# Moving the output rows of a deformable 3x3 convolution down by one, so that half of them read the sample tile in place

**Profiler page.** How to read it: one execution, slowest core, us unless ns; L and a number is a source line. 1 busy time by engine, 2 the same in 40 slices (tenths; PEclk the granted TensorE clock), 3 DMA queues, 4 the chain that set the end, 5 groups by cost and what they waited for, 6 DMA issues and landing times.

```text
span 4812.7 us, 94838 instructions
## 1 busy us (share of the span) xinstructions
PE 4568.1 (95%) x27996; PEld 2124.6 (44%) x27996; DVE 4509.8 (94%) x3628; ACT 3510.1 (73%) x4638; POOL 1451.4 (30%) x491
## 2 busy tenths in 40 slices
PE   4999999999999999999999999999999999999998
PEld 2444444444444444444444444444444444444444
DVE  7999999999999999999999999999999999999997
ACT  7788767776677766777667776677766777677774
POOL 2223332223322232222332223222233222332223
PEclk9999999999999999999999999999999999999999
DMA  7999889888798888888888888889878888788887
GB/s 241 241 250 247 231 205 239 233 237 211 203 238 230 232 211 210 235 230 235 206 211 233 231 229 208 214 229 242 231 201 215 233 236 234 191 226 231 234 235 188
DMA packets 678175, 1084.88 MB, mean 225 GB/s; under 512 B 118208, under 2 KB 562592, under 8 KB 677792
## 3 DMA queue, kind: packets, MB, share of 16 engines
q1 hardware_dynamic: 636320, 929.92, 75.7%
q10 hardware_dynamic: 41472, 151.01, 9.9%
HBM read 625.91 MB, written 150.99 MB: 161 GB/s over the span
## 4 chain that ended last, share of the span: by engine, by line
PE 57%; SPq 17%; issue 13%; DVE 5%; DMA 3%; ACT 2%; POOL 1%; DVEq 0%; POOLq 0%
PE p_off L557 37%; PE p_out L557 20%; SPq L243 7%; DMA samp_dn<-samp 3%; SPq L304 3%; DVE near L742 1%; SPq L292 1%; SPq L294 1%; SPq L287 1%; SPq L293 1%; SPq L286 1%; ACT shift L503 1%; DVE samp L719 1%; ACT p_off L508 1%; SPq L285 1%
## 5 line engine op out<-in xcount | busy, mean ns | idle before, releaser
L557 PE MATMUL p_off<-ring,wt 128*64 128x384 f32 x18432 | 3062.0, 488 | 29.2 <-issue 24.0
L376 POOL TENSOR_TENSOR near<-ring,near 128x1544 f32<-128x1544 f32 x384 | 1339.0, 3487 | 3282.2 <-DVE near L756 3281.7
L557 PEld LDWEIGHTS p_off<-ring,wt 128*64 128x64 f32 x18432 | 1403.3, 137 | 1612.6 <-issue 1456.6
L557 PE MATMUL p_out<-samp_up,wt 128*64 128x384 f32 x4608 | 1596.6, 497 | 142.2 <-DMA samp_dn<-samp 120.1
L557 PE MATMUL p_out<-samp_dn,wt 128*64 128x384 f32 x4608 | 1598.4, 497 | 0.0
L503 ACT ACTIVATE shift<-p_off,bias 128x768 f32<-128x768 f32 x768 | 688.1, 896 | 1140.2 <-PE p_off L557 1135.7
L732 DVE COPY_PREDICATED near<-p_off,ring 128x2292 f32<-128x2292 uint32 x384 | 1063.4, 2769 | 213.2 <-ACT p_off L508 196.8
L557 PEld LDWEIGHTS p_out<-samp_up,wt 128*64 128x64 f32 x4608 | 628.0, 139 | 986.4 <-issue 896.7
L432 ACT ACTIVATE near<-ring 128x2304 f32<-128x2304 f32 x385 | 814.4, 2115 | 1.1 <-DVEq L678 1.1
L508 ACT ACTIVATE p_off<-p_off,bias 128x768 f32<-128x768 f32 x768 | 672.2, 875 | 24.9
L751 DVE TENSOR_TENSOR near<-near,ring 128x1544 f32<-128x1544 f32 x384 | 679.8, 1770 | 0.1
(11 more groups left out here) (47 smaller groups left out, 545.7 us busy)
## 6 DMA issues: line engine op xcount, KB each, us to landing
ring<-in_x SPq DMA_DIRECT2D x3079, 144.0 KB, 3.3
out<-res SPq DMA_DIRECT2D x1536, 96.0 KB, 3.6
stat_in<-in_x ACTq DMA_DIRECT2D x288, 512.0 KB, 4.9
samp_up<-samp SPq DMA_DIRECT2D x384, 289.5 KB, 3.0
samp_dn<-samp SPq DMA_DIRECT2D x384, 289.5 KB, 3.0
samp_up<-samp SPq DMA_DIRECT2D x760, 48.2 KB, 2.8
samp_dn<-samp SPq DMA_DIRECT2D x760, 48.2 KB, 3.1
ring<-in_x SPq DMA_DIRECT2D x36, 512.0 KB, 4.8
```

Source lines behind the costliest of these rows:

```text
L376: nc.gpsimd.tensor_tensor(pair, base, pair, ALU.add).then_inc(v_xlerp, 1)
L557: mm = nc.tensor.matmul(dst[half * HALF:(half + 1) * HALF, g, 0:W], wt[:, conv_no, dx, :], src[:, g, dx:dx + W], start=(dx == 0), stop=(dx ...
```

**Starting point.**

- time, median of 3: 4825.73 us (4825.3 to 4831.91)
- profiled execution: 4814.81 us, span 4812.7 us
- PE busy: 4568.1 us (95%)
- DVE busy: 4509.8 us (94%)
- ACT busy: 3510.1 us (73%)
- POOL busy: 1451.4 us (30%)
- DMA queue 1 (SyncE's): 929.92 MB, 75.7% of 16 engines
- mean granted clock of TensorE: 0.986

**Computes.**

```
def _L0_conv_ref(x, w_off, b_off, w_dcn, b_dcn):
    off = (sigmoid(conv2d(x, w_off, b_off, 1)) - 0.5) * 2.0
    ...                      # ix, iy: own pixel minus offset, reflected at the border
    sampled = v00*(1-wy)*(1-wx) + v01*(1-wy)*wx + v10*wy*(1-wx) + v11*wy*wx
    return conv2d(sampled, w_dcn, b_dcn, 1)

def _gn(v, G=16, eps=1e-5): ...    # mean and variance of groups of 2 channels

x = x + _L0_conv_ref(_gn(x), w_off, b_off, w_dcn, b_dcn)
```

**Patch.** A step's output rows are now one further down than its sample rows. Their upper half then needs just the four rows that stand in `samp`, which TensorE reads in place; the lower half needs `samp_low`, the samples shifted by two rows. It is filled by one transfer of 64 partitions from the same tile (`own_low`) and one or two of 64 partitions that bring the next rows (`next_low`), the first row group of the next step among them. The top row of each image falls outside this, and gets three matmuls, one VectorE operation and a store of its own; the sample tile is now held until TensorE has read it.

```
         samp = sb("samp", [P, NU, G, WP])
-        samp_up = sb("samp_up", [P, NU, G, WP])
-        samp_dn = sb("samp_dn", [P, NU, G, WP])
+
+        samp_low = sb("samp_low", [P, NU, G, WP])
+
+        samp_top = sb("samp_top", [P, WP])
         res = sb("res", [P, NO, G, W])
+        res_top = sb("res_top", [C, W])
...
-        ROWS_IN, MOVED, LAST, STORED = QR * G * 16, 5 * 16, 16, QR * 16
+        ROWS_IN, STORED = QR * G * 16, QR * 16
+
+        OWN_LOW, NEXT_LOW = 16, [32 if k == 0 else 16 for k in range(NU)]
...
                 hold(sp, "sp", samp_done, n + 1 + CREDIT)
                 hold(sp, "sp", out_mm, n - LAG + 1 + CREDIT)
-                a, z = u % NU, (u - 1) % NU
-                if s != 0:
-                    sp.dma_start(samp_dn[P - C:P, z, G - 1], samp[0:C, a, 0]).then_inc(dn_last[z], 16)
-                sp.dma_start(samp_up[C:P, a], samp[0:P - C, a]).then_inc(moved[a], 16)
-                sp.dma_start(samp_up[0:C, a, 1:G], samp[P - C:P, a, 0:G - 1]).then_inc(moved[a], 16)
-
+                a = u % NU
+                if a != 0:
+                    in_order = samp_low.rearrange("p n g w -> p (n g) w")
+                    sp.dma_start(in_order[HALF:P, a * G - 1:a * G + G - 1], samp[0:HALF, a]).then_inc(next_low[a], 16)
+                else:
+                    if s == 0:
+                        sp.sem_inc(next_low[a], 16)
+                    else:
+                        sp.dma_start(samp_low[HALF:P, NU - 1, G - 1], samp[0:HALF, a, 0]).then_inc(next_low[a], 16)
+                    sp.dma_start(samp_low[HALF:P, a, 0:G - 1], samp[0:HALF, a, 1:G]).then_inc(next_low[a], 16)
+                sp.dma_start(samp_low[0:HALF, a], samp[HALF:P, a]).then_inc(own_low[a], 16)
                 if s == 0:
-                    sp.wait_ge(fills, b * FILLS + ROW_ABOVE)
-                above = beyond[0:C, :] if s == 0 else samp[P - C:P, z, G - 1]
-                sp.dma_start(samp_up[0:C, a, 0], above).then_inc(moved[a], 16)
-                sp.dma_start(samp_dn[0:P - C, a], samp[C:P, a]).then_inc(moved[a], 16)
-                sp.dma_start(samp_dn[P - C:P, a, 0:G - 1], samp[0:C, a, 1:G]).then_inc(moved[a], 16)
+                    sp.dma_start(samp_top[C:P], samp[0:P - C, a, 0]).then_inc(top_in, 16)
                 if s == STEPS - 1:
-                    sp.wait_ge(fills, b * FILLS + SAMPLES_BELOW)
-                    sp.dma_start(samp_dn[P - C:P, a, G - 1], beyond[P - C:P, :]).then_inc(dn_last[a], 16)
-
-
-            def store(n, b, row0, u):
+                    hold(sp, "sp", fills, b * FILLS + SAMPLES_BELOW)
+                    sp.dma_start(samp_low[HALF:P, a, G - 1], beyond[HALF:P, :]).then_inc(below_in, 16)
+
+
+            def store(n, b, row0, u, first, last):
                 hold(sp, "sp", out_done, n + 1 + CREDIT)
                 for r in range(QR):
-                    sp.dma_start(own_rows(out, b, row0 + r), res[r * C:(r + 1) * C, u % NO]).then_inc(stored[u % NO], 16)
+                    rows = G - 1 if last and r == QR - 1 else G
+                    sp.dma_start(own_rows(out, b, row0 + r + 1, rows),
+                                 res[r * C:(r + 1) * C, u % NO, 0:rows]).then_inc(stored[u % NO], 16)
+                if first:
+                    hold(sp, "sp", top_done, b + 1)
+                    sp.dma_start(own_rows(out, b, 0, 1), res_top.rearrange("p (g w) -> p g w", g=1)).then_inc(top_stored, 16)
...
-            for t in (samp_up, samp_dn, samp):
-                nc.gpsimd.memset(t[:], 0.0).then_inc(tiles_ready, 1)
...
+                if s == STEPS - 3:
+
+                    pool.wait_ge(out_done, n - 3 + CREDIT)
+                    pool.wait_ge(v_xlerp, n)
+                    lay_row(ring[:, NX - 1, DOWN, G - 1, 1:W + 1], QR - 1, b * FILLS + SAMPLES_BELOW)
+                    pool.wait_ge(fills, b * FILLS + ROW_BELOW)
                 x_lerp(n, u)
...
-            def output(b, i, u):
+            def output(b, i, u, last):
                 n, a = b * STEPS + i * U + u, u % NU
-                pe.wait_ge(moved[a], (uses(b, i, u, NU) + 1) * MOVED)
-                pe.wait_ge(dn_last[a], (uses(b, i, u, NU) + 1) * LAST)
+                pe.wait_ge(own_low[a], (uses(b, i, u, NU) + 1) * OWN_LOW)
+                pe.wait_ge(next_low[a], (uses(b, i, u, NU) + 1) * NEXT_LOW[a])
+                if last is not None:
+                    pe.wait_ge(below_in, last * 16)
+                else:
+                    pe.wait_ge(next_low[(a + 1) % NU], (uses(b, i, u + 1, NU) + 1) * NEXT_LOW[(a + 1) % NU])
                 pe.wait_ge(out_done, n + CREDIT)
-                conv(p_out, OUTC, samp_up[:, a], samp_dn[:, a]).then_inc(out_mm, 1)
+                conv(p_out, OUTC, samp[:, a], samp_low[:, a]).then_inc(out_mm, 1)
+
+            def first_row(b, fresh):
+                pe.wait_ge(top_in, (b + 1) * 16)
+                pe.wait_ge(fills, b * FILLS + ROW_ABOVE)
+                if not fresh:
+                    pe.wait_ge(top_done, b)
+                for dx in range(KW):
+                    mm = nc.tensor.matmul(p_top[0:HALF, 0:W], wt[:, OUTC, dx, :], samp_top[:, dx:dx + W],
+                                          start=(dx == 0), stop=(dx == KW - 1))
+                mm.then_inc(top_mm, 1)
...
+                if s == LAG:
+                    first_row(b, fresh)
                 if not (fresh and s < LAG):
-                    output(b, i, u - LAG)
+                    output(b, i, u - LAG, b if s == LAG - 1 else None)
...
-                                               ring[:, u % NX, MID, :, 1:W + 1],
+                                               ring[:, u % NX, DOWN, :, 1:W + 1],
...
+            def first_result(b, fresh):
+
+                dve.wait_ge(top_mm, b + 1)
+                if not fresh:
+                    dve.wait_ge(top_stored, b * 16)
+                nc.vector.scalar_tensor_tensor(res_top[:, :], p_top[0:C, 0:W], bias[0:C, 2:3], ring[0:C, 0, MID, 0, 1:W + 1],
+                                               ALU.add, ALU.add).then_inc(top_done, 1)
...
-                dve.wait_ge(moved[z], (uses(b, i, u - 3, NU) + 1) * MOVED)
-                dve.wait_ge(moved[(z + 1) % NU], (uses(b, i, u - 2, NU) + 1) * MOVED)
-                dve.wait_ge(dn_last[(z - 1) % NU], (uses(b, i, u - 4, NU) + 1) * LAST)
+                dve.wait_ge(out_mm, n - NU + 1 + CREDIT)
                 dve.wait_ge(v_yprod, n + 1)
                 nc.vector.tensor_tensor(line(samp[:, z]), line(near[:, t, 1]), line(near[:, t, 0]),
```

More of the change, by code:

```diff
@@ L61, in image, with own_rows @@
         return t[bass.ds(b, 1), :, :, :].rearrange("b c h w -> (b c) h w")
-    def own_rows(t, b, row0):
-        return image(t, b)[:, bass.ds(row0, G, QR), :]
+    def own_rows(t, b, row0, n):
+        return image(t, b)[:, bass.ds(row0, n, QR), :]
     def image_rows(b, row, n):
@@ L123, in conv_kernel @@
         p_stat = ps("p_stat", [P, 512])
+        p_top = ps("p_top", [P, 512])
         consts_in = sem("consts_in")
@@ L129, in conv_kernel @@
         weights_ready = sem("weights_ready")
-        tiles_ready = sem("tiles_ready")
         pads_ready = sem("pads_ready")
         rows_in = [sem(f"rows_in_{k}") for k in range(AHEAD)]
-        moved = [sem(f"moved_{k}") for k in range(NU)]
-        dn_last = [sem(f"dn_last_{k}") for k in range(NU)]
+        own_low = [sem(f"own_low_{k}") for k in range(NU)]
+        next_low = [sem(f"next_low_{k}") for k in range(NU)]
+        below_in = sem("below_in")
+        top_in = sem("top_in")
+        top_mm = sem("top_mm")
+        top_done = sem("top_done")
+        top_stored = sem("top_stored")
         stored = [sem("stored_even"), sem("stored_odd")]
@@ L278, in step @@
                     before = s is not None and s < LAG
-                    store(n - LAG, b - 1 if before else b, (STEPS + s - LAG if before else m - LAG) * SR, u - LAG)
+                    store(n - LAG, b - 1 if before else b, (STEPS + s - LAG if before else m - LAG) * SR, u - LAG,
+                          s == LAG, s == LAG - 1)
                 hold(sp, "sp", samp_done, n + 1 + CREDIT)
                 hold(sp, "sp", out_mm, n - LAG + 1 + CREDIT)
-                a, z = u % NU, (u - 1) % NU
@@ L307, in _ @@
             for k in range(NU):
-                sp.sem_inc(moved[k], MOVED)
-                sp.sem_inc(dn_last[k], LAST)
+                sp.sem_inc(own_low[k], OWN_LOW)
+                sp.sem_inc(next_low[k], NEXT_LOW[k])
             for k in range(NO):
@@ L314, in _ @@
                 s = STEPS - LAG + late
-                store((B - 1) * STEPS + s, B - 1, s * SR, s)
+                store((B - 1) * STEPS + s, B - 1, s * SR, s, False, late == LAG - 1)
             for k in range(2):
                 sp.wait_ge(stored[k], (B * STEPS // 2 + 1) * STORED)
+            sp.wait_ge(top_stored, B * 16)
             for k in range(AHEAD):
@@ L344, in root, with lay_row @@
                 nc.gpsimd.tensor_tensor(rstd[:, :], gvar[:, :], minus_half[:, :], ALU.pow).then_inc(root_done, 1)
```

(25 more changed lines are left out.)

**Estimate beforehand.** The prediction took SyncE's nearly full queue, whose late copies make TensorE wait, to bound the kernel. From 4826 us it took 120 of waits and 50 of slow products and added 16 for top rows: 4672 us, between 4625 and 4745.

**Effect.** The kernel now needs 3.3% less time.

The changed kernel takes 4665.68 us (median of 4 runs, 4664.52 to 4672.65) against 4825.51 us for the kernel before: ratio 0.9668, 95% interval 0.9656 to 0.968, or 160 us less.

A forecast was written before the change was run, and what follows sets the result against it.

The forecast's parts named there:

- the gaps at the edge of the queue's loop: On SyncE's queue, where its loop turns: named as coming on top of 10.0 us of work a step, with no size.
- TensorE's flow is broken by copies that land late: Before TensorE's output product: 120.1 us in 69 waits, traced along SyncE's queue; nearly all of it was to go.
- The queue is late because 10.0 us of issue for a step of 11.62 us fill it: SyncE's loads, stores and six copies take 10.0 us a step; removing 3.67 copies saves 2.3 us, leaving 7.7 us.
- the first theory: The number of issues on SyncE's queue sets the pace: 3.67 copies fewer a step take away nearly all 120 us of waits.
- The slow product behind a wait: TensorE's output product after a wait takes 5.41 us for 3.87; 69 at up to 1.54 us, half counted, 50 us.
- The top rows, 16 us: The top row of eight images adds six TensorE passes of 0.32 us each, 16 us in all.
- The strongest rival: Waits come from the transfer's own 4.38 us latency and stay: 4842 us; slower by over 0.2% had chance 0.04.
- Bytes: In the copies of the samples: the change halves the bytes they move; no time of its own was given.

The follow-up runs named there:

- one kernel took 4817 us: The changed kernel with `own_low` alone cut into four transfers of 16 partitions and `next_low` left whole; 4817.4 us, ratio 0.9981 to the kernel before.
- another 4702 us: The kernel before with two 48 KB copies into `samp_dn` joined into one of 96 KB in two steps of three; 4702.4 us, ratio 0.9741.

**Why the number came out right and most of the reason for it was wrong.**

The forecast was 4672 us (4625 to 4745) and the kernel took 4666 us. That the two agree is luck in the main. The main cause of the 160 us is one that the forecast named only in passing, as the gaps at the edge of the queue's loop, and gave no price: in the kernel before, SyncE's queue stood still for 3 to 4 us at each of the 35 turns of its inner loop in images 1 to 7, while instructions were fetched, and the change happened to move and shorten that loop so that it no longer did. The kernel before with nothing changed but 48 idle instructions (increments of a semaphore that nobody waits for) ahead of SyncE's loops takes 4677 us (ratio 0.9693, 0.9674 to 0.9712): 149 us of the 160, with all six copies in place.

- *TensorE's flow is broken by copies that land late, because SyncE's queue, which issues them, is late.* Right. TensorE waited 120.1 us in 69 places for the copies before and 26.9 us in 20 after.
- *The queue is late because 10.0 us of issue for a step of 11.62 us fill it, so that 3.67 issues fewer cure it.* This is the step that failed. The issues shrank as forecast, but with six issues a step and no gap at the turns of the loop the old kernel already keeps up nearly: in image 0, where its loop does not fetch, TensorE is busy 447.56 of 450 us. The changed kernel, with its copies whole or cut up to make six issues again, and with idle instructions that move its loop, gives the four cases. Behind the time of the whole kernel stands that of one image, from the queue's turn into image 2 to its turn into image 7 in the profiled execution, divided by five:

| | no gap in images 1 to 7 | gap at each turn |
|---|---|---|
| 2.33 issues a step | 4665.7 us; 570.7 us an image | 4706.1 us; 579.7 us an image |
| 6 issues a step | 4688.8 us; 576.2 us an image | 4817.9 us; 594.7 us an image |

By the whole times the issues alone cost 23 us, the gap alone 40 us, both together 152 us, so 89 us seem to belong to their meeting. But idle instructions move the loop of image 0 as well, and of these four kernels the one of 4665.7 us alone has the gap there, where it loses 12 us. The times of one image are free of that: the issues alone cost 5.5 us, the gap alone 9.0 us, both together 24.0 us, so 9.5 us belong to their meeting, for seven images an estimated 38, 63, 168 and 67 us. A step that holds 10 us of issue has 1.6 us to make good a halt of 3 to 4; one with 7.7 us has 3.9 us.
- *The same number of issues should cost the same.* Not so, and this is what gave the first theory away: with 5.33 issues a step one kernel took 4817 us (284 packets of instructions fetched for SyncE) and another 4702 us (134 packets).
- *The slow product behind a wait, half of 106 us, so 50 us.* About right. TensorE's busy time fell by 41.3 us although the top rows added 8 x 1.95 = 15.6 us, so the other products together became 57 us shorter. Of the slow product of 5.41 us (1989.14 to 1994.55), behind 4.6 us of which TensorE was busy for 0.4, the granted clock is 0.75 of 2.4 GHz, between the levels of 1.2 and 2.4; in the 7.74 us behind it it is 1.00. The mean over the whole kernel rose from 0.986 to 0.994.
- *The top rows, 16 us.* Right: six passes in 1.95 us per image, and no engine is recorded as waiting for them.
- *The strongest rival: the waits come from the landing of the transfer and not from the queue.* Wrong for this change: the awaited transfer grew from 48 to 193 KB in two steps of three and lands in 3.0 us, and the waits fell to 26.9 us. It is real a step further: with every copy written twice, at 386 KB, it lands in 4.6 us and the kernel takes 4788 us, though its inner loop has no gap in images 1 to 7. Whether the size of the transfer or the fuller DMA engines make it late is not shown.
- *Bytes.* That the copies move half of what they did is worth little here. The old kernel without the gap moves all of them and is 12 us slower than the changed one, each timed beside its own runs of the kernel before, with intervals of the two ratios that overlap. The changed kernel pays for the gap in image 0 in this. From image 2 to 6 the old kernel takes 594.5 us an image, without the gap 573.9, and the changed one 570.7: of 23.8 us the gap makes 20.6, and all that the change does to the data 3.2, an estimated 26 us for eight images. No run has the changed kernel free of the gap in every image.

The row that should have raised the question was there before the forecast. The chain of waits in the kernel before had a piece of 3.04 us of issue, between the last copy and the next load, and one like it every 75 us or so, which is six steps:

```profile
1973.34 3.04 issue
```

It was taken for a small extra on a full queue. Six steps of 11.62 us are 69.7 us; the next turns of the chain stand at 2048.69, 2123.41, 2197.97 and 2271.46 us, 74.5 us apart on the mean, so some 4.8 us were lost at each turn, and at that pace the 35 turns of images 1 to 7 make 168 us, enough for the whole gain. A halt that comes once in a loop turn deserves a rival of its own.

The Trainium skill, Runtime: NRT & Kernel Launch, section Instruction fetch mechanics, says that a taken branch whose target lies outside the two pages of 256 instructions that the engine holds forces a fetch before execution goes on. The traces agree. In the kernel before, in all 41 halts (35 at the inner loop's turns and six at those of the loop over images, which is many pages long and halts in every kernel), a packet of instructions starts to move 0.9 us or more behind the branch, and the queue goes on some 1.1 to 1.4 us after it has landed.

They agree on which places are bad, too, once the instructions are counted in the trace. A turn of the inner loop of images 1 to 7 is 302 recorded instructions of SyncE in the kernel before and 280 in the changed one, more than one page, so it touches two pages or three, depending on where it begins. With SyncE's instructions numbered from 0 in the order in which they first run:

| kernel | inner loop of images 1 to 7 | halt at its turns |
|---|---|---|
| before | 939 to 1240 | yes |
| before, 28 idle instructions ahead | 967 to 1268 | yes |
| before, 48 idle instructions ahead | 987 to 1288 | no |
| changed | 862 to 1141 | no |
| changed, 100 idle instructions ahead | 962 to 1241 | yes |

If pages begin at number 206 and every 256 instructions from there, the loops with a halt touch three pages, so that the branch back leads out of the two last ones, and the others touch two. This holds for all 20 inner loops of the ten kernels that ran, image 0's included; its loop is at 209 to 503 in the kernel before (no halt) and at 191 to 463 in the changed one (halt). The 206 is fitted to the runs afterwards (207 does as well), and no run was made to test it. By this count a loop of 302 instructions meets a bad place at 46 of 256 beginnings and one of 280 at 24, an estimate: the change made its loop shorter by 22 instructions, and so less likely to halt, but the place where it begins is luck.

**What to carry to other kernels.**

Before a gain or a loss is put down to what a change does to the data, compare the packets of the instruction queue and the gap at the turn of each unrolled loop: a change of any kind moves the code behind it, and here that alone was worth 3%. A control that costs nothing is the old kernel with some idle instructions ahead of the loops, at several counts: here 28 left the halt in place and 48 removed it. And cutting a transfer in pieces tests the count of issues only if the loop then still has the halt or still lacks it, for the halt and the full queue cost more together than the sum of each alone (24.0 us an image against 14.5).

**What was unexpected of the hardware.**

- SyncE's inner loop, 280 to 302 recorded instructions in images 1 to 7, fetches about five packets of 8 KB at each turn in some places of its stream and next to none in others. With a fetch the next load starts 3 to 4 us later. Placement changed the time by 129 to 149 us of 4820 where a step had six copies, and by 40 us where it had two or three.
- A bad place can also be worse than another bad one: the kernel before took 4847 us with 28 idle instructions ahead (ratio 1.0045, 1.0031 to 1.0059) and 4826 us with none, at 284 packets each. Why is not known.
- A copy within the chip's memory of 193 KB lands as soon as two smaller ones of 48 KB did (3.0 us for 3.1 and 2.8 us), and the issue of each takes the queue 0.5 to 0.6 us whatever its size. At 386 KB, with the DMA engines fuller, it lands in 4.6 us.
